# Composing convolutions on eight cores: 32-row products as tiles of the array, second lifts on TensorE, and one feed-forward piece of 20 products

## The chip, the cores and the metric

One Trainium2 chip, 8 NeuronCores; each core takes 16 of the 128 batch elements and runs the same program. The time is the device time of the slowest core in microseconds.

## The reference

The input x is 128 x 32 x 512, with a style vector of 64 per batch element. Two blocks follow each other, each with four modulated 1D convolutions (32 channels, 3 taps) and a feed-forward network over the 512 positions:

```python
out = x
for i, typ in enumerate(('same', 'upsample', 'same', 'downsample')):
    out = _layer(out, style, weights[i], biases[i], mod_w[i], mod_b[i], typ)
# in _layer: the weights are scaled by the style and demodulated
s = style @ mw.T + mb
weight = SCALE * w * s[:, None, :, None]
demod = lax.rsqrt(jnp.sum(weight * weight, axis=(2, 3)) + EPS)
# block 0: a gated network, H = 512, I = 1376; block 1: 16 heads, 32 -> 128 -> 32, on permuted positions
x = x + _L0_ffn_ref(_L0_cond_ref(x, cond_512, ...), L0_ffn_w_gate_up, L0_ffn_w_down)
x = x + _L1_ffn_ref(_L1_cond_ref(x, cond_512, ...), L1_ffn_up, L1_ffn_down, L1_ffn_perm)
```

All in float32.

## The kernel before

**Composing.** The four convolutions of a block (L = 0 or 1) are linear between their biases, so each core multiplies them together for each of its 16 samples into one filter, the taps, and applies that by `convolve` (L851). Composing has three steps in two halves of 8 samples (256 columns): `STEPS` lists them as (half, step), so that n = 0, 1 are the first steps, 2, 3 the second, 4, 5 the third. `step` issues the products of a step (L555; L561, L562; L570 to L572), `step_end` those whose output has only 32 rows (L590, L593), and `keep` copies the results from PSUM to SBUF on VectorE and scales them by the style (L616, for the third step L614). Float32 products stand in the trace as two records each. `step` n waits until `keep` n - 2 is done.

**Styles ahead of it.** `style_products` gives the modulation of all layers; `styles` on VectorE forms it, squares it and the weights (L376 to L389); `first_sums` and `style_sums` (L363, L355) add up the squares; `demodulation` (L410 to L413) turns them into inverse roots with a refinement, first for one layer, whose factor the first step's `seeds` need (`first_matrix`, L527), then block by block, between the `keep`s of VectorE. `second_lifts` on GpSimd (L500 to L509) builds the matrices of the second step for both blocks from the weights. `style_rows` (L371) spreads one factor over all rows, and `last_factors` (L534) makes it the scale of the third step. `keep_warm` (L1025) issues products of 128 columns on zeros: `WARM_UPS` = (6, 3, 5) of them at three places.

**Order.** Everything is written out by hand as one instruction list an engine, held together by semaphores: `sync` from L938 (inputs, then the pieces of the feed-forward weights, then `shift_taps`, L631, which copies the taps shifted for each half, then the residual), `gpsimd` from L980, `tensor` from L1053, `scalar` from L1204, `vector` from L1260. On TensorE the steps of block 1 stand between products of `net_products` (L657), a small copy of block 0's network for the edges, whose values VectorE works out in `net_values` (L743 to L802), and the convolutions of block 0. The last `step` of block 1 stands just ahead of the feed-forward.

**Feed-forward of block 0.** The 1376 inner columns are cut into 11 pieces, `FCH`: ten of 128 and the last of 96. Each float32 operand is split into a high and a low part, a matrix product is high x high, low x high and high x low (`three`, L924 to L926), of 512 columns each. `gate_up` makes 2 x 4 x 3 products a piece, ScalarE applies SiLU (L1232), VectorE multiplies by the second half (L1309) and splits, `down` multiplies on two pieces later. ScalarE (`piece_high`) and GpSimd (`piece_low`, L920) split the weights. GpSimd starts on them when the net values are complete.

## Time and profile before

| what | value |
|---|---|
| median of 3 runs | 176.68 us (176.61 to 177.24) |
| the profiled execution, its time | 176.62 us |
| its span on the slowest core | 174.8 us |
| spans of the 8 cores | 173.3 to 174.8 us |
| mean granted TensorE clock of the cores | 0.980 to 1.000 |
| TensorE busy (products) | 165.1 us, 94% of the span |
| VectorE, ScalarE, GpSimd busy | 77.1, 52.2, 76.5 us |

The span is the time from the first to the last instruction of a core. Busy times of matmuls overlap one another in the pipeline; the spacing of their starts tells what one costs. The clock is given as a share of 2.4 GHz.

### The profile page before, as it was taken

To read this page: it belongs to the slowest core of one execution; us is meant where nothing else is said; L and a number is where in the kernel's file an instruction comes from. 1 tells how busy PE (TensorE), PEld (TensorE's weight loads), DVE (VectorE), ACT (ScalarE), POOL (GpSimd) and SP (SyncE) were. 2 spreads that over 40 slices of the span, in tenths; PEclk is the share of its full clock that TensorE was granted. 3 is DMA by queue.
4 is the path that set the end of the run, shared out by engine and by line. 5 is a ranking of instruction groups with operands and counts; after the bars stand their busy time and mean duration, and the time that the engine had idled before them with its cause. 6 is when DMAs were issued, how large, how long until landed. Compare 5 with 4: busy or idle time off the path is not lost.

```text
span 174.8 us, 2467 instructions; the slowest of 8 cores (173.3 to 174.8 us)
## 1 busy us (share of the span) xinstructions
PE 165.1 (94%) x928; PEld 133.9 (77%) x928; DVE 77.1 (44%) x196; ACT 52.2 (30%) x92; POOL 76.5 (44%) x85
## 2 busy tenths in 40 slices
PE   6599989999999999999999999999999999999980
PEld 6498658889788888888888888887788899976520
DVE  7767989156514421304040404324263385483550
ACT  6332295005214314417131313110600000527740
POOL 8487880009933484391625446960020000450053
PEclk9858999999999999999999999999999999999999
DMA  4589937844499975315030000000016437360023
GB/s 103 172 241 292 296 115 192 226 199 119 113 266 333 246 281 181 115 65 180 11 128 0 0 0 0 0 4 0 0 40 195 118 107 179 96 202 33 0 84 156
DMA packets 15243, 22.24 MB, mean 127 GB/s; under 512 B 1824, under 2 KB 10656, under 8 KB 14976
## 3 DMA queue, kind: packets, MB, share of 16 engines
q1 hardware_dynamic: 10912, 12.98, 25.4%
q10 hardware_dynamic: 3680, 7.01, 12.8%
q0 software_dynamic: 640, 2.10, 3.5%
q8 instruction: 7, 0.11, 0.3%
q14 instruction: 4, 0.03, 0.0%
HBM read 15.01 MB, written 3.15 MB: 104 GB/s over the span
## 4 chain that ended last, share of the span: by engine, by line
PE 85%; DVE 6%; DMA 2%; ACT 2%; issue 1%; POOLq 1%; POOL 1%; ACTq 0%; SPq 0%; DVEq 0%
PE bank L925 17%; PE bank L926 17%; PE bank L924 17%; PE bank L851 11%; PE bank L1151 5%; PE bank L657 3%; DMA style<-in_style 2%; PE bank L561 2%; PE bank L1166 2%; PE bank L562 2%; PE bank L1025 1%; ACT z_hi L872 1%; DVE taps L614 1%; PE bank L555 1%; PE bank L1182 1%
## 5 line engine op out<-in xcount | busy, mean ns | idle before, releaser
L920 POOL TENSOR_TENSOR u_lo<-raw,u_hi 128x1024 fp32r<-128x1024 f32 (+1 forms) x11 | 26.5, 2414 | 43.6 <-ACT d_hi L914 30.4
L1309 DVE TENSOR_TENSOR hid<-hid,bank 128x512 f32<-128x512 f32 (+1 forms) x11 | 7.6, 687 | 57.2 <-PE bank L926 57.2
L926 PE MATMUL bank<-z_hi,u_lo 128*128 128x512 f32 (+1 forms) x84 | 32.7, 390 | 0.0
L924 PE MATMUL bank<-z_hi,u_hi 128*128 128x512 f32 (+1 forms) x84 | 32.7, 389 | 0.0
L925 PE MATMUL bank<-z_lo,u_hi 128*128 128x512 f32 (+1 forms) x84 | 32.7, 389 | 0.0
L851 PE MATMUL bank<-taps,xin 128*126 128x128 f32 (+1 forms) x192 | 23.4, 275 | 0.0
L851 PEld LDWEIGHTS bank<-taps,xin 128*126 128x126 f32 (+1 forms) x192 | 22.4, 190 | 0.7 <-issue 0.4
L925 PEld LDWEIGHTS bank<-z_lo,u_hi 128*128 128x128 f32 (+1 forms) x84 | 15.6, 185 | 3.6
L924 PEld LDWEIGHTS bank<-z_hi,u_hi 128*128 128x128 f32 (+1 forms) x84 | 15.6, 185 | 3.5
L926 PEld LDWEIGHTS bank<-z_hi,u_lo 128*128 128x128 f32 (+1 forms) x84 | 15.6, 185 | 3.5
L1232 ACT ACTIVATE hid<-bank 128x512 f32<-128x512 f32 (+1 forms) x11 | 6.6, 598 | 37.9 <-PE bank L926 33.7
L924 PE MATMUL bank<-d_hi,hid_hi 128*128 128x512 f32 (+1 forms) x44 | 17.2, 390 | 0.0
L925 PE MATMUL bank<-d_lo,hid_hi 128*128 128x512 f32 (+1 forms) x44 | 17.2, 390 | 0.0
L926 PE MATMUL bank<-d_hi,hid_lo 128*128 128x512 f32 (+1 forms) x44 | 17.1, 389 | 0.0
L914 ACT ACTIVATE u_hi<-raw 128x1024 fp32r<-128x1024 f32 (+1 forms) x11 | 11.4, 1036 | 18.0 <-PE bank L926 10.9
L920 POOL TENSOR_TENSOR d_lo<-raw,d_hi 128x512 fp32r<-128x512 f32 (+1 forms) x11 | 14.1, 1285 | 0.0
L1012 POOL DMA_INDIRECT picked<-x_columns,pcol_i x4 | 4.0, 1006 | 22.7 <-DMA x_columns<-columns 21.8
L817 ACT ACTIVATE rows<-bank 6x512 fp32r<-6x512 f32 x4 | 2.3, 587 | 34.0 <-PE bank L678 33.9
L1253 ACT ACTIVATE hid<-bank 128x512 f32<-128x512 f32 x16 | 8.3, 604 | 6.6 <-PE bank L1166 6.6
L924 PEld LDWEIGHTS bank<-d_hi,hid_hi 128*128 128x128 f32 (+1 forms) x44 | 8.3, 188 | 1.8
L925 PEld LDWEIGHTS bank<-d_lo,hid_hi 128*128 128x128 f32 (+1 forms) x44 | 8.3, 188 | 1.7
L926 PEld LDWEIGHTS bank<-d_hi,hid_lo 128*128 128x128 f32 (+1 forms) x44 | 8.3, 188 | 1.7
(163 smaller groups left out, 240.2 us busy)
## 6 DMA issues: line engine op xcount, KB each, us to landing
raw<-in_gu ACTq DMA_DIRECT2D x7, 512.0 KB, 5.2
raw<-in_dn ACTq DMA_DIRECT2D x7, 256.0 KB, 5.8
raw<-in_gu SPq DMA_DIRECT2D x3, 512.0 KB, 8.4
taps<-taps SPq DMA_DIRECT2D x8, 192.0 KB, 3.4
taps<-taps SPq DMA_DIRECT2D x4, 288.0 KB, 3.3
xin<-in_xc SPq DMA_DIRECT2D x1, 1024.0 KB, 7.8
res<-in_xr SPq DMA_DIRECT2D x1, 1024.0 KB, 5.4
x_rows<-res SPq DMA_DIRECT2D x4, 256.0 KB, 2.0
```

Source lines behind the costliest of these rows:

```text
L657: last = MM(dst.rearrange("p g s n -> p (g s) n"), bd[:, l * KT + k, :], src.rearrange("p g s n -> p (g s) n"), start=(n == 0), stop=(n == ...
L851: last = MM(dst[0:n], xin[:, b, 1 + s:1 + s + n], taps[:, J * (1 - s):J * (2 - s), CH * b:CH * (b + 1)], start=(bb == 0 and s == 1), stop= ...
L914: last = nc.scalar.activation(high, src, ACT.Copy)
L920: last = G.tensor_tensor(low, src, high.bitcast(F32), ALU.subtract)
L924: MM(dst, a_hi, b_hi, start=first, stop=False)
L925: MM(dst, a_hi, b_lo, start=False, stop=False)
L926: return MM(dst, a_lo, b_hi, start=False, stop=final)
L1012: G.indirect_dma_start(picked[:, q, :], None, x1_columns, bass.IndirectOffsetOnAxis(ap=pcol_i[:, q:q + 1], axis=0)).then_inc(N.picked, 16)
L1151: last = MM(perm_banks[part][:, own], gather[:, j, P * q:P * (q + 1)], (z_hi, z_lo)[part][:, j, own], start=(hh == 0 and j == 0), stop=(hh ...
L1232: nc.scalar.activation(hid[0:m, c % 2, :], pair(c)[0][0:m, :], ACT.Silu).then_inc(S.act_done, 1)
L1253: nc.scalar.activation(hid1[:, h, :], head_banks[h % len(head_banks)][:, :], ACT.Gelu).then_inc(N.act_done, 1)
L1309: V.tensor_tensor(hid[0:m, c % 2, :], hid[0:m, c % 2, :], pair(c)[1][0:m, :], ALU.mult).then_inc(S.mul_done, 1)
```

## The change

- **Piece of 96.** Piece 6 (`SHORT`) is now the one of 96 columns. Its first product's weights hold its 96 gate columns and the last 32 of its up columns; the second's hold the high and the low part of the other 64 side by side, so 8 products do for 12. VectorE adds the two halves of that result.
- **Steps.** The second step's two products over 32 rows and the third step's products of small tiles run on 32 rows of the array, each two of them in different row groups and different banks. For this `keep` writes the first step's end twice, at rows 96 to 127 (`h1b`) and 0 to 31 (`h1c`). First steps are issued ahead of both ends.
- **Second lifts.** A small table comes first on ScalarE's queue (`early_in`); GpSimd spreads it (3 operations), TensorE makes the lifts of both blocks (6 products of 64 columns ahead of the steps, 5 behind the first ends, L = both), ScalarE copies them (`keep_lifts`, 3 copies a block).
- **Styles.** ScalarE squares the weights (`Square`), VectorE adds those of the first layer, GpSimd all of them; ScalarE takes the root and the sum straight from PSUM. VectorE keeps the reciprocals, GpSimd takes over the refinement and the layer factors. `keep` of block 1's first half comes ahead of that of block 0's last step.
- **Loads and clears.** One transfer for the style table; the constants behind the inputs; several clears move to later places or get smaller. `WARM_UPS` = (6, 1).

```diff
 FF = 1376
-FCH = [(c, min(P, FF - c)) for c in range(0, FF, P)]
-NF = len(FCH)
+NF = math.ceil(FF / P)
...
+SHORT, SHORT_ROWS = 6, FF % P
+REST = P // 2
+FCH = [(P * c, P) for c in range(SHORT)] + [(P * SHORT, SHORT_ROWS)]
+FCH += [(P * c + SHORT_ROWS, P) for c in range(SHORT, NF - 1)]
 GATE_UP = 2 * J
...
+def second_lifts(pe, part):
...
+    for a in (range(AHEAD), range(AHEAD, N_REACH))[part]:
+        last = MM(lift_products[:, a].rearrange("p l o -> p (l o)"),
+                  spread[own_rows, a].rearrange("p q o -> p (q o)"), w2, start=True, stop=True)
+    if part == 1:
+        last.then_inc(products_ready, 1)
+def last_second_lifts(pe):
...
+    for a in range(N_LAST):
+        last = MM(last_products[KT * CH:P, a].rearrange("p l o -> p (l o)"), last_spread[own_rows, a], w2,
+                  start=True, stop=True)
+    last.then_inc(products_ready, 1)
...
+    pool.wait_ge(weights_squared, 2)
+    G.tensor_tensor(wide_sum[:], wio[:, :, 0, :], wio[:, :, 1, :], ALU.add).then_inc(squares_added, 1)
+    pool.wait_ge(squares_added, 1)
+    some, rest = (x.unsqueeze(2).to_broadcast([P, BLOCKS, J, CH]) for x in (wide_sum[:], wio[:, :, 2, :]))
+    G.tensor_tensor(wsq[:], some, rest, ALU.add).then_inc(squares_added, 1)
...
+def style_root(act, b, first):
...
+    src, dst = (b[:, 0:TB], first_dj[:]) if first else (by_layer(b), dj[:])
+    nc.scalar.activation(dst, src, ACT.Sqrt, bias=eps[:, 0:1]).then_inc(roots, 1)
+    to = first_va[:] if first else va[:]
+    nc.scalar.activation(to, src, ACT.Copy, bias=EPS).then_inc(summed, 1)
...
+def reciprocals(dve, block):
+    dve.wait_ge(roots, 2)
+    y = dj[:, layers_of(block), :]
+    V.reciprocal(y, y).then_inc(inverse, 1)
+def demodulation(pool, block):
...
+    G.tensor_tensor(t, y, y, ALU.mult).then_inc(refined, 1)
+    pool.wait_ge(refined, done + 1)
+    G.tensor_tensor(t, t, v, ALU.mult).then_inc(refined, 1)
+    pool.wait_ge(refined, done + 2)
+    G.tensor_scalar(t, t, -0.5, 1.5, ALU.mult, ALU.add).then_inc(refined, 1)
+    pool.wait_ge(refined, done + 3)
+    G.tensor_tensor(y, y, t, ALU.mult).then_inc(demodulated, 1)
...
     if st == 1:
         pe.wait_ge(X.lift2, N_LIFT2)
-        pe.wait_ge(lift2_padded, L + 1)
-        la, lb = (x.rearrange("p a b -> p (a b)") for x in (lift2a[L][:], lift2w[L][:]))
-        for c0, at in ((0, 0), (3 * CH, HN)):
-            MM(a[:, at:at + HN], la[:, c0:c0 + P], h1a[:, half], start=True, stop=False)
-            last = MM(a[:, at:at + HN], lb[:, c0:c0 + P], seeds[L][:, half], start=False, stop=True)
...
+        b = second_bank(L, hh)
+        MM(a[:, 0:HN], la[:, 0:P], h1a[:, half], start=True, stop=False)
+        MM(b[:, 0:HN], la[:, KT * CH:KT * CH + P], h1a[:, half], start=True, stop=False)
+        MM(a[:, 0:HN], lb[:, 0:P], h1b[L][:, half], start=False, stop=True)
+        last = MM(b[:, 0:HN], lc, h1c[:, half], start=False, stop=True)
         last.then_inc(X.lifted, 1)
     if st == 2:
         if L == 0:
...
-        MM(a[:, 0:HN], lift3b[L][:, 0:P], h2b[:, half], start=True, stop=True)
         MM(a[:, HN:2 * HN], lift3a[L][:, 0:P], h2a[:, half], start=True, stop=False)
-        MM(a[:, HN:2 * HN], lift3b[L][:, P:2 * P], h2b[:, half], start=False, stop=True)
...
+        k = slice(CH, 2 * CH)
+        MM(a[0:CH, HN:2 * HN], lift3b[L][k, P:P + CH], h2b[k, half], start=False, stop=False)
+        k = slice(0, CH)
+        MM(b[last_rows(L, n), 0:HN], lift3a[L][k, P:P + CH], h2a[k, half], start=True, stop=True)
+        MM(a[:, 0:HN], lift3b[L][:, 0:P], h2b[:, half], start=False, stop=True).then_inc(X.lifted, 1)
...
 def last_rows(L, n):
     hh, st = STEPS[n]
-    at = CH * hh if (L, st) in SIDE_BY_SIDE else P - CH if st == 0 else 0
+    at = CH * hh if (L, st) != (1, 2) else 0
...
 def step_end(pe, L, n):
...
+    hh, k = n, slice((KT - 1) * CH, KT * CH)
+    half = slice(hh * HN, (hh + 1) * HN)
+    MM(first_end(L, hh), lift1[L][k, P:P + CH], seeds[L][k, half], start=True, stop=True).then_inc(sems[L].lifted, 1)
...
+    if (L, st) == (0, 0):
+        dve.wait_ge(first_made, hh + 1)
+    else:
+        dve.wait_ge(X.lifted, n + 1)
...
-    tiles = {0: ((h1a, a, 0, full), (h1b[L], a, HN, own)), 1: ((h2a, a, 0, full), (h2b, a, HN, full)),
+    from_end = (bank[4], 0) if L == 0 else (a, HN)
+    tiles = {0: ((h1a, a, 0, full), (h1b[L], *from_end, own), (h1c, *from_end, own)), 1: ((h2a, a, 0, full), (h2b, second_bank(L, hh), 0, full)),
...
     for dst, src, at, r in tiles:
+        if (L, st) == (0, 0) and dst is h1b[L]:
+            dve.wait_ge(X.lifted, 2)
...
+    if c == SHORT:
+        rest = raw[:, c % RAWS, J * P:n].rearrange("p (j m) -> p j m", j=J)
+        at = 0 if up_part is u_hi else REST
+        pairs = u_hi[:, c % UBUFS, J * P:].rearrange("p (j m) -> p j m", j=J)[:, :, at:at + REST]
+        return (raw[:, c % RAWS, 0:J * P], up_part[:, c % UBUFS, 0:J * P]), (rest, pairs), down_parts
...
     def _(sp):
-        sp.dma_start(style[:, 0:WIO], d["style"][:, 0:WIO]).then_inc(style_in, 16)
-        sp.dma_start(style[:, WIO:STYLE_COLS], d["style"][:, WIO:STYLE_COLS]).then_inc(squares_in, 16)
-        sp.dma_start(const[:], d["const"]).then_inc(const_in, 16)
+        sp.dma_start(style[:], d["style"]).then_inc(style_in, 16)
+        sp.wait_ge(first_in, 16)
+        sp.dma_start(lifts[0][:, LIFT3A:], d["lifts"][0][:, LIFT3A:]).then_inc(third_in, 16)
         sp.wait_ge(S.lift_in, 16)
-        sp.wait_ge(third_in, 16)
-        sp.dma_start(lifts[1][:], d["lifts"][1]).then_inc(N.lift_in, 16)
         for L in range(BLOCKS):
             sp.dma_start(compact[L][:], d["bd"][L]).then_inc(sems[L].net_in, 16)
+            if L == 0:
+                sp.dma_start(lifts[1][:], d["lifts"][1]).then_inc(N.lift_in, 16)
         sp.dma_start(ends[:], d["ends"]).then_inc(S.ends_in, 16)
         sp.dma_start(xin[:, :, 0:NBLK], d["xc"]).then_inc(S.x_in[0], 16)
+        sp.dma_start(const[:], d["const"]).then_inc(const_in, 16)
         for c in range(RAWS):
...
-        G.memset(turned[:], 0.0).then_inc(turned_cleared, 1)
-        G.memset(seeds[0], 0.0).then_inc(below_seeds, 1)
+        for part in range(3):
+            spread_tables(pool, part)
+        second_factor(pool)
+        add_squares(pool)
         for L in range(BLOCKS):
             G.memset(diag[L][:].bitcast(F32), 0.0).then_inc(below_diagonals, 1)
-        for L in range(BLOCKS):
-            second_lifts(pool, L, Link(pool, sems[L].lift2))
+        G.memset(h3[:, 2, :], 0.0).then_inc(taps_cleared, 1)
+        demodulation(pool, 0)
+        first_layers_factor(pool, 0)
+        diagonal(pool, 0)
+        demodulation(pool, 1)
+        first_layers_factor(pool, 1)
         first_matrix(G, pool, 1)
         first_ends(pool)
...
+                if c == SHORT and which == 1:
+                    for j in range(J):
+                        MM(dst, weight(u_hi, c, which, j), z_hi[:, j, :], start=(j == 0), stop=False)
+                        last = MM(dst, weight(u_hi, c, which, j), z_lo[:, j, :], start=False, stop=(j == J - 1))
+                    last.then_inc(ready, 1)
+                    continue
...
         style_products(pe, bank[4])
+        second_lifts(pe, 0)
+        first_sums(pe, bank[6])
+        second_lifts(pe, 1)
+        style_sums(pe, bank[5])
         keep_warm(WARM_UPS[1])
-        first_sums(pe, bank[6])
-        style_sums(pe, bank[5])
-        keep_warm(WARM_UPS[2])
-        for hh in range(2):
-            step(pe, 0, hh)
-            step_end(pe, 0, hh)
+        for do in step, step_end:
+            for hh in range(2):
+                do(pe, 0, hh)
+        last_second_lifts(pe)
         step(pe, 0, 2)
         step(pe, 0, 3)
         step(pe, 0, 4)
         style_rows(pe, 0, bank[6])
         step(pe, 0, 5)
-        step_end(pe, 0, 4)
...
+        act.dma_start(lifts[0][:, 0:LIFT3A], d["lifts"][0][:, 0:LIFT3A]).then_inc(S.lift_in, 16)
         act.wait_ge(idle_ready, 1)
         nc.scalar.activation(warm[:, 0:1], idle[0:PICK_ROWS, 0:1], ACT.Sqrt)
-        act.wait_ge(zeroed, 1)
+        square_weights(act)
+        style_root(act, bank[6], True)
+        style_tables(act)
+        style_root(act, bank[5], False)
+        for L in range(BLOCKS):
+            for which in range(2):
+                keep_lifts(act, L, which)
+        widen(act, 0)
+        group_factors(act)
+        act.wait_ge(zero_made, 1)
         for g in range(SUBS):
             nc.scalar.activation(rows[:, g, :], zero_raw[:], ACT.Copy)
         act.wait_ge(const_in, 16)
         nc.scalar.activation(pick[:], pick_raw, ACT.Copy).then_inc(consts, 1)
...
-        second_factor(dve, link)
-        demodulation_sums(dve, bank[5], False)
+        reciprocals(dve, 0)
         keep(dve, 0, 0)
         keep(dve, 0, 1)
-        demodulation(dve, link, 0)
-        first_layers_factor(dve, 0)
+        reciprocals(dve, 1)
         keep(dve, 0, 2)
         keep(dve, 0, 3)
-        demodulation(dve, link, 1)
-        first_layers_factor(dve, 1)
         last_factors(dve, 0, bank[6])
         keep(dve, 0, 4)
+        keep(dve, 1, 0)
         keep(dve, 0, 5)
-        keep(dve, 1, 0)
         keep(dve, 1, 1)
         net_values(dve, 0, link, 1)
...
+            if c == SHORT:
+                highs, from_lows = (r.rearrange("p (b n) -> p b n", b=GB) for r in (up_rows[0:REST, :], up_rows[REST:P, :]))
+                lows = xin[0:REST, 0:GB, 0:NBLK]
+                V.tensor_copy(lows, from_lows).then_inc(S.rest_added, 1)
+                dve.wait_ge(S.rest_added, 1)
+                V.tensor_tensor(highs, highs, lows, ALU.add).then_inc(S.rest_added, 1)
+                V.tensor_tensor(gate[REST:m], gate[REST:m], pair(c)[0][m:P, :], ALU.mult)
+                dve.wait_ge(S.rest_added, 2)
+                m = REST
+            V.tensor_tensor(gate[0:m], gate[0:m], up_rows[0:m, :], ALU.mult).then_inc(S.mul_done, 1)
...
-WARM_UPS = (6, 3, 5)
+WARM_UPS = (6, 1)
```

## Rows read from the trace of the kernel before

**Rows 1.** Spans and granted clocks of the cores

```profile
core 0: 174.8 us, clock 0.980
...
core 5: 173.4 us, clock 1.000
```

**Rows 2.** The page, section 4: shares of the chain that ended last, by engine

```profile
PE 85%; DVE 6%; DMA 2%; ACT 2%; issue 1%; POOLq 1%; POOL 1%; ACTq 0%; SPq 0%; DVEq 0%
```

**Rows 3.** The chain in order of time, 0 to 52: start us, us, what

```profile
1.19 4.03 DMA style<-in_style
...
9.14 2.24 PE bank L1025 x10
...
14.63 0.43 PE bank L561 x2
...
18.88 0.47 DVE dj L410
...
21.20 0.70 DVE last_scale L534
...
21.95 0.45 issue
...
25.51 0.70 PE bank L561 x2
...
47.72 0.43 PE bank L1041
...
50.67 0.23 PE bank L924
```

**Rows 4.** Windows, core 0, then core 1: busy us (count) by engine, PEclk, DMA

```profile
4.00:7.50 3.50, 1.69 (x40) 1.38 (x40) 2.69 (x9) 1.54 (x4) 1.13 (x4) 1.00 0.44 135
...
7.50:10.90 3.40, 2.87 (x14) 2.88 (x14) 2.90 (x11) 0.57 (x4) 2.95 (x7) 0.50 0.76 245
10.90:14.30 3.40, 3.40 (x11) 2.77 (x10) 1.55 (x5) 2.28 (x5) 2.95 (x7) 0.50 0.95 292
14.40:17.80 3.40, 3.40 (x17) 2.89 (x16) 2.92 (x9) 0.00 (x0) 2.27 (x6) 1.00 0.98 289
...
7.70:11.00 3.30, 3.30 (x16) 3.21 (x16) 2.99 (x9) 0.42 (x4) 2.85 (x7) 0.50 0.83 257
```

**Rows 5.** Timeline of TensorE, 20 to 32: start us, us, line, operation, shape, records

```profile
20.96 0.63 PE L593 MATMUL bank<-h,lifts 128*32 128x256 f32 x4
...
30.60 0.59 PE L572 MATMUL bank<-h,lifts 128*128 128x256 f32 x2
31.12 0.62 PE L593 MATMUL bank<-h,lifts 128*32 128x256 f32 x2
31.67 0.60 PE L851 MATMUL bank<-taps,xin 128*128 128x128 f32 x3
```

**Rows 6.** Single lines, L616 and L527: duration ns min/median/max, first and last start, forms

```profile
L616 DVE TENSOR_TENSOR h<-bank,tab x14: 414/424/430, 13.1 to 30.7; 128x256 f32<-128x256 f32 x12, 32x256 f32<-32x256 f32 x2
...
L527 POOL TENSOR_TENSOR second_seed<-lifts,tab x2: 611/612/613, 21.7 to 22.3; 96x256 f32<-96x256 f32 x2
```

**Rows 7.** Timelines of ScalarE (0 to 9) and VectorE (8 to 11.2, 26.5 to 27.2)

```profile
1.66 1.28 ACT L1206 ACT_TABLE_LOAD   x1 [1.66 <-PEq L1482]
...
8.40 0.25 DVE L410 RECIPROCAL first_dj<-first_dj 128x16 f32<-128x16 f32 x1 [0.28 <-ACT first_dj L397]
...
9.92 1.02 DVE L527 TENSOR_TENSOR h<-lifts,tab 96x256 f32<-96x256 f32 x2
...
26.83 0.26 DVE L746 TENSOR_TENSOR net_two<-net_two,bt 128x96 f32<-128x96 f32 x1
```

**Rows 8.** Single line, L1309: VectorE's multiplication in the feed-forward

```profile
L1309 DVE TENSOR_TENSOR hid<-hid,bank x11: 684/687/689, 53.5 to 125.7; 128x512 f32<-128x512 f32 x10, 96x512 f32<-96x512 f32 x1
```

**Rows 9.** Timelines of SyncE's queue (20 to 47) and GpSimd (24 to 47)

```profile
23.55 8.98 SPq L631 DMA_DIRECT2D taps<-taps  x12
...
38.92 2.37 POOL L920 TENSOR_TENSOR u_lo<-raw,u_hi 128x1024 fp32r<-128x1024 f32 x1 [13.15 <-DVE turned L802]
```

More of the change, by code:

```diff
@@ new lines, in add_first_squares, with add_squares @@
+        def add_first_squares(dve):
+            own = slice(2 * CH, 3 * CH)
+            dve.wait_ge(weights_squared, 1)
+            x = first_squares[own]
+            V.tensor_tensor(x[:, 0, :], x[:, 0, :], x[:, 1, :], ALU.add).then_inc(first_added, 1)
+            dve.wait_ge(first_added, 1)
+            some, rest = (x[:, k, :].unsqueeze(1).to_broadcast([CH, J, CH]) for k in (0, 2))
+            V.tensor_tensor(first_wsq[own], some, rest, ALU.add).then_inc(first_added, 1)
+        def add_squares(pool):
+            pool.wait_ge(weights_squared, 2)
[3 more added lines that the diff above has]
+            G.tensor_tensor(wsq[:], some, rest, ALU.add).then_inc(squares_added, 1)
```

280 lines of the change are left out of this document (160 added, 120 removed).

## The prediction

> **What bounds the kernel now.** I read the spans of the cores first: the slowest needs 174.8 us at a mean clock of 0.980, core 5 needs 173.4 at 1.000 [rows 1]. Then the shares of the chain that ended last: TensorE carries 85% of it, VectorE 6% [rows 2]. Then that chain in order of time [rows 3]. From 47.72 on it is TensorE alone, one product each 0.23 us. Before that it changes hands: the style transfer until 5.22, filler products from 9.14, the second lift from 14.63, VectorE from 18.88 to 25.5, then TensorE from 25.51. The windows show a second thing in the same stretch [rows 4]: on core 0 TensorE was busy for 1.69 of the 3.50 us up to 7.5, and then the granted clock was 0.50 (1.2 GHz) until 14.3. In that time it was busy 2.87 of 3.40 us, then 3.40 of 3.40, and after that the clock was 1.00 (2.4 GHz). On core 1 a stretch of 3.30 us without a pause stood before the rise. The sum is made against the profiled execution, 176.62 us, 1.8 more than its span of 174.8; it is 0.06 below the median of 176.68.
>
> **The feed-forward piece.** Piece 6 becomes the one of 96 rows. Its second half needs 8 products instead of 12, four fewer at 0.23: **-0.91**, in a stretch that is TensorE alone. VectorE gets a copy, an addition and one more multiplication of 512 columns there, each at most 0.69 [rows 8]: 2.1 us. They lie beside the 24 products of piece 7 (5.4 us), and what waits for them, the products of piece 8 and those over piece 6, comes behind these. If that cover were gone it would cost up to 2.1. The last piece grows from 96 to 128 rows: columns, not rows, set the products' durations, and its conversions run a piece ahead; nothing.
>
> **What a pair of small tiles costs.** A whole product of 256 columns takes 0.43 us, two records 0.216 apart. Two products of 32 output rows, issued as a pair, take 0.63, and one alone takes 0.62 [rows 5]: the two run fully side by side. The last whole record before them starts at 30.60 + 0.216, the tile at 31.12, its second record at 31.36, the next whole one at 31.67. So there is 0.31 on entering and leaving where whole ones follow at 0.216, and a pair within a row of whole products takes 0.64. The Trainium skill's TensorEngine Tiling (Array Packing), Key Properties, says that a change of tiling mode drains the engine; rows 5 agree, and without that drain each pair would be 0.43 and the sum over six pairs on the path 1.2 us lower. Rows 5 are of tiles in different columns. For different row groups no row shows it: the bounds are 0.64 (side by side) and 1.07 (one after the other). I take 0.64, since rows 5 are the same array split the other way.
> So a second step goes from four whole products (1.73) to two and a pair (1.50). A third step goes from three and its end (1.94, in block 0 with one pair of ends for two steps) to 1.50. The first steps of block 0 go from four whole to two and a pair of ends, also 1.50.
>
> **Up to the second step.** One style transfer instead of two: landed by 4.9, my estimate, against 5.22 (bounds 4.4 and 5.4; less is in flight beside it, but it is one piece). The squares move to ScalarE and GpSimd, and the first layer's sum goes from PSUM straight to the root; I estimate that the reciprocal starts at 7.4 instead of 8.40. From there to the seed's product is 1.52 as now (8.40 to 9.92 [rows 7]): first half ready at 9.35. The filler of 3 and 5 products shrinks to 1, so the first product starts at 9.4, where it is now 11.38 (9.14 + 2.24).
> That gain of 2.0 is mostly spent. At half clock the two products and the pair of ends are done at 12.3. Each half now needs three copies, not two, each 0.42 whatever its rows [rows 6], and the second waits for both ends: the first half is kept at 13.25. Behind the ends stand five new products of 64 columns (1.07 at half clock, results at 13.3), and ScalarE's two copies of them, 0.3 each: the second step starts at **14.0**, against 14.63. Block 1's copies, queued behind on ScalarE, end at 14.9, before step 3 needs their bank. The Trainium skill, same page, PSUM Bottleneck, warns that tiles speed the products and not what empties PSUM. Rows 6 agree; were it otherwise the second step could start at 12.4.
>
> **Second and third steps, with the clock as now.** Steps 2 and 3 end at 16.9. The product of row factors follows step 4 at 18.4, last_scale runs from 18.9 to 19.6 (0.70), and the 0.51 until the first copy is taken as it is (21.89 to 22.40, "issue" in rows 3). The demodulation that stood on VectorE between 18.88 and 21.20 is on GpSimd: from a reciprocal at 15.15, four operations of 64 columns and two factors at some 0.3 (a 256-column one is 0.61 [rows 6]) put block 1's factors at 17.1 and its seeds, 2 x 0.61, at 18.35. TensorE wants them at 20.15, a cover of 1.8. Block 0's diagonal is ready at 14.0, wanted at 18.4; GpSimd's spread tables end before 7, where the lifts wait for them.
> Then the copies: 20.1 to 21.2 (step 4), a wait until 21.75 for block 1's ends, three copies until 23.05, and step 2 of block 1 starts at 23.15 instead of 25.51. This gains 2.36. But VectorE still has step 5 (to 24.2) and block 1's other half (to 25.5, one copy more) ahead of the first net values, so these are ready at 26.25 instead of 27.09 [rows 7], and TensorE stands idle for 1.6 us: only **-0.84** is left. From there to the convolution TensorE sets the pace, 0.76 + 2 x 1.50 for the 4.53 of 27.14 to 31.67: **-0.76**. Block 1's last step behind the convolutions: **-0.35**. The shifts of taps, 8.98 us of issue [rows 9], start at 21.2, 2.3 earlier, and their first reader 1.5 earlier: their cover grows. SP's queue now waits for the small first load and has the constants behind the inputs; both are early by microseconds. GpSimd's first piece, waiting for the net at 38.92 and needed at 47.72 after 3.6 us of work, keeps its cover; the moved clears run in it.
> Sum: 0.84 + 0.76 + 0.35 + 0.91 = 2.86, so **173.8 us if the clock rises at 14.3 as now**.
>
> **The clock.** Seven of the eight filler products behind the style products go; six small lift products come. In the stretch of 4 to 7.5 TensorE then works some 1.4 us instead of 1.69, so I expect the fall of rows 4 on core 0 again, and on cores that escape it today. Ahead of the rise it now worked from 10.9 to 14.3 without a pause. With the change there is a pause from 13.3 to 14.0, and unbroken work starts at 14.0. If it takes as long again, the rise comes near 17.7. At half clock a step takes 2.85: step 2 ends at 16.85 and step 3 at 18.8 instead of 16.9. **+1.9**, and everything behind moves with it. Forecast: 176.62 - 2.86 + 1.9 = 175.6, its own range 174.8 to 176.3 by the landing of style.
>
> **Rivals.** (1) The clock costs nothing more: it rises by 14.3, 173.8, or never falls, and then the first steps end 1.6 earlier, 172.2. For: core 5 at 1.000 today. Against: less filler.
> (2) The clock stays low through steps 4 and 5 too, rising between 21 and 24.6: step 5 ends at 23.6 to 25.3 and not at 22.0: 177.0 to 178.6. For: the small products and pairs leave most of the array unused. Against: core 1's rise after 3.3 us of work.
> (3) Slower than before: **row groups do not run side by side**. Place: the pairs of the second and third steps. Price 0.43 each, twice that at half clock, for seven of eight (one lies in the idle 1.6 us): 3.6 on the forecast, 179.2. It decides from 0.15 us a pair, where 175.6 becomes 176.6. Against: rows 5. The Trainium skill's TensorE: Matmul & The Clock Gate, Part 3, says that tiles in different row groups overlap; no row of this case shows it.
> (4) What comes ahead of the steps does not do what it says: style lands at 5.4 (+0.5), or ScalarE's squares bring another table load of 1.28 [rows 7], hidden if it comes before the style: 176.2 to 176.9.
>
> **How the numbers follow.** Forecast 0.42, (1) 0.30, (2) 0.13, (3) 0.07, (4) 0.08. The range 172.7 to 177.3 leaves out (3), most of (2) and the low end of (1). About 0.5% (0.88 us) is what a measurement of this kernel can tell from no change. Faster by more (below 175.8): (1) and two thirds of the forecast, 0.57. Within it: the rest of the forecast, (4), the low end of (2), 0.31. Slower: 0.12.
>
> **What would show it.** Right: the feed-forward 0.9 shorter with 20 products in piece 6; granted clock 0.50 until past 17; step 2 near 14.0 behind ScalarE's copies; TensorE idle over 1 us before the second net product; records of a pair of row groups starting within 0.02 us of each other. Wrong: a clock of 1.00 by 14.3; four starts 0.2 apart in a pair; GpSimd's seeds later than step 5. It fails most easily by the moment of the rise.

## The result

The changed kernel is slower: 187.17 us (median of 4 executions, 183.86 to 188.41) against 176.96 for the kernel before on the same chip. The ratio of these medians is 1.058; by the two lower executions alone, 183.86 and 186.47, it is 1.046 (95% interval 1.033 to 1.060). Left out of every ratio, range and count in this document are five executions of 195.10 to 203.28 us, one of them of the kernel before (199.06), in which from two to all eight cores ran at a mean granted clock of 0.81 to 0.92, whatever the kernel. In the profiled execution of the changed kernel, 188.41 us, all eight cores are late, core 0 most. Its spans, as in [rows 1]:

```profile
core 0: 186.6 us, clock 0.991
core 1: 180.8 us, clock 0.991
...
core 3: 179.5 us, clock 0.933
...
core 7: 179.0 us, clock 0.943
```

Core 0 of before needed 174.8. Its mean clock of 0.991 here looks no worse than the 0.980 of before, and that is misleading. The records give the clock only from the first change that they hold, and on core 0 the first is a rise at 46.87 us. Ahead of it the column shows 1.00 while the products are spaced as at the low level. The chain in order of time, core 0 (start us, us, what), shows where the time went; it answers to [rows 3].

```profile
9.57 0.53 PE bank L1158 x2
10.11 1.71 PE bank L647 x4
...
43.18 4.50 PE bank L969 x24
...
52.72 2.65 PE bank L969 x24
```

The first gate product of the feed-forward, before and after, in the timelines of TensorE on core 0 (start us, us, line, operation, shape, records):

```profile
47.65 0.50 PE L1041 MATMUL bank<-z_hi,u_hi 128*128 128x512 f32 x1
...
60.26 0.58 PE L1181 MATMUL bank<-z_hi,u_hi 128*128 128x512 f32 x1
```

It starts 12.6 us later. (The 47.72 of [rows 3] is from the chain, which counts a product from the end of the one before it.) From there to the end of the span it is 126.3 us instead of 127.2. The same 24 records of the convolution take 4.50 us at 43.18 and 2.65 at 52.72; the rise at 46.87 lies within the first group. By this spacing the products up to 43 ran at 1.2 GHz, where the kernel before had 2.4 from 14.3 on. The tiles themselves, in the same timeline of the changed kernel:

```profile
14.79 1.19 PE L660 MATMUL bank<-h,lift2a 128*128 128x256 f32 x2 [0.77 <-ACT lift2c L448]
15.77 1.06 PE L661 MATMUL bank<-h,lift2a 128*128 128x256 f32 x2
16.76 0.79 PE L663 MATMUL bank<-h,lift2w 32*128 32x256 f32 x1
16.77 0.79 PE L664 MATMUL bank<-h1c,lift2c 32*128 32x256 f32 x1
...
17.92 1.22 PE L660 MATMUL bank<-h,lift2a 128*128 128x256 f32 x2
...
21.08 1.22 PE L672 MATMUL bank<-h,lifts 128*128 128x256 f32 x2
```

The two tiles of a pair start 0.01 us apart, so the row groups do work side by side. A second step takes 3.13 us (14.79 to 17.92) at 1.2 GHz.

What TensorE did in the meantime is seen best on core 3, whose records hold a fall at 8.77 and a rise at 32.66. Windows, TensorE only (us, busy us and records, PEclk, DMA share, GB/s), with the columns of [rows 4]:

```profile
5.40:8.80 3.40, 2.65 (x18) 1.00 0.94 243
9.00:12.40 3.40, 3.40 (x17) 0.50 0.95 248
12.40:15.80 3.40, 2.63 (x10) 0.50 0.94 305
15.80:19.20 3.40, 3.40 (x10) 0.50 1.03 305
19.20:22.60 3.40, 3.40 (x12) 0.50 0.58 184
22.60:26.00 3.40, 3.40 (x11) 0.50 0.01 2
26.00:29.40 3.40, 3.40 (x11) 0.50 0.61 176
29.40:32.70 3.30, 3.30 (x11) 0.51 0.49 119
32.70:36.00 3.30, 3.12 (x19) 1.00 0.78 217
```

From 15.8 to 32.7 TensorE is never idle, and the clock stays at 1.2 GHz. On core 0 of before, the last idle time ahead of the rise at 14.33 ended at 8.05, as its timeline shows (the bracket is the idle time before and its releaser):

```profile
8.05 1.09 PE L355 MATMUL bank<-sq,wsq 128*128 128x64 f32 x4 [0.54 <-DVE sq L389]
```

So 6.3 us of unbroken work stood ahead of the rise there, and 17 us do not bring it here. What differs is the kind of work: products on all 128 rows there, a mix of these and tiles of 32 rows here. The rest is about that.

### The profile page after: what moved, and what is told of

Its sections match the earlier page's. It is cut to its first block, busy times and chain, and to the rows that moved or that the text cites. A ratio compares the mean times of both kernels' runs of the same rounds, so it can differ in the third digit from the quotient of the medians.

```text
span 186.6 us, 2492 instructions; the slowest of 8 cores (179.0 to 186.6 us)
## 1 busy us (share of the span) xinstructions
PE 178.6 (96%) x932; PEld 138.9 (74%) x932; DVE 77.3 (41%) x191; ACT 55.0 (29%) x103; POOL 72.0 (39%) x80
## 4 chain that ended last, share of the span: by engine, by line
PE 90%; DVE 2%; issue 2%; DMA 2%; ACT 1%; POOL 1%; POOLq 1%; ACTq 0%; DVEq 0%
PE bank L1048 15%; PE bank L1050 15%; PE bank L1049 15%; PE bank L969 11%; PE bank L1289 4%; PE bank L775 4%; PE bank L663 2%; PE bank L678 2%; PE bank L660 2%; PE bank L1304 2%; PE bank L672 2%; PE bank L675 2%; PE bank L661 2%; PE bank L647 2%; DMA style<-in_style 2%
## 5 line engine op out<-in xcount | busy, mean ns | idle before, releaser
L1048 PE MATMUL bank<-z_hi,u_hi 128*128 128x512 f32 x80 | 31.1, 389 | 0.0
L1049 PE MATMUL bank<-z_lo,u_hi 128*128 128x512 f32 x80 | 31.1, 389 | 0.0
L1050 PE MATMUL bank<-z_hi,u_lo 128*128 128x512 f32 x80 | 31.1, 389 | 0.0
L969 PE MATMUL bank<-taps,xin 128*126 128x128 f32 (+1 forms) x192 | 25.2, 288 | 0.0
L969 PEld LDWEIGHTS bank<-taps,xin 128*126 128x126 f32 (+1 forms) x192 | 24.5, 204 | 0.4
L1050 PEld LDWEIGHTS bank<-z_hi,u_lo 128*128 128x128 f32 x80 | 15.0, 188 | 3.1
L1049 PEld LDWEIGHTS bank<-z_lo,u_hi 128*128 128x128 f32 x80 | 15.0, 188 | 3.1
L1048 PEld LDWEIGHTS bank<-z_hi,u_hi 128*128 128x128 f32 x80 | 15.0, 188 | 3.1
L1048 PE MATMUL bank<-d_hi,hid_hi 128*128 128x512 f32 (+1 forms) x44 | 17.1, 390 | 0.0
L1049 PE MATMUL bank<-d_lo,hid_hi 128*128 128x512 f32 (+1 forms) x44 | 17.1, 390 | 0.0
L1050 PE MATMUL bank<-d_hi,hid_lo 128*128 128x512 f32 (+1 forms) x44 | 17.1, 389 | 0.0
L1038 ACT ACTIVATE u_hi<-raw 128x1024 fp32r<-128x1024 f32 (+2 forms) x12 | 11.5, 967 | 16.7 <-PE bank L1050 8.3
L733 DVE TENSOR_TENSOR h<-bank,tab 128x256 f32<-128x256 f32 (+1 forms) x14 | 5.5, 419 | 11.7 <-PE bank L664 6.0
```

The lines of the kernel that those rows point to most:

```text
L733: last = V.tensor_tensor(dst[:, half].rearrange("p (b o) -> p b o", b=HB), src[r, at:at + HN].rearrange("p (b o) -> p b o", b=HB), factor( ...
L969: last = MM(dst[0:n], xin[:, b, 1 + s:1 + s + n], taps[:, J * (1 - s):J * (2 - s), CH * b:CH * (b + 1)], start=(bb == 0 and s == 1), stop= ...
L1038: last = nc.scalar.activation(high, src, ACT.Copy)
L1048: MM(dst, a_hi, b_hi, start=first, stop=False)
L1049: MM(dst, a_hi, b_lo, start=False, stop=False)
L1050: return MM(dst, a_lo, b_hi, start=False, stop=final)
```

## Experiments

Each batch ran on one chip with the kernel before beside it (medians 177.80, 176.88, 177.10 and 177.59). The time is that of the slowest of eight cores, so one core that lacks the clock sets it. I therefore also count the cores with a span above 180 us. The kernel before had none in 54 executions; the changed kernel had 27 of 32. "Whole" is a product that uses all 128 rows of the array, "fillers" are the whole products of zeros ahead of the steps.

**Fillers put back** into the changed kernel.

```
-WARM_UPS = (6, 1)
+WARM_UPS = (6, 3, 5)
...
                 second_lifts(pe, 0)
+                keep_warm(WARM_UPS[1])
                 first_sums(pe, bank[6])
                 second_lifts(pe, 1)
                 style_sums(pe, bank[5])
-                keep_warm(WARM_UPS[1])
+                keep_warm(WARM_UPS[2])
```

> The changed kernel with the filler products of before put back: six at the start, three after the first two lift products, five ahead of the first steps (the change has six and one). Nothing else is altered. Theory A (the fillers): the clock is missed because TensorE gets fewer whole-array products before the first steps; then core 0 shows the raised clock by about 15 us, the feed-forward part starts near 48 us and not 60.6, and the time is 175 to 178 us. Theory B (the tiles): the clock stays low because the second and third steps run as products of 32 rows; then nothing rises before the convolution, gate and up start at 60 to 62 us and the time is 186 to 189 us, with up to 1.2 us lost to five more fillers.

176.67, 185.22, 176.70 and 185.40 us. In the profiled one (176.67) every core has the clock by 14 us, though core 5 loses it again from 25.28 to 28.69. In the two good ones no core is above 174.9; in the other two a single core is at 183.4 and 183.6. Theory A holds for most cores, not for all.

**The kernel before with fewer fillers** (6, 0, 1).

```
-WARM_UPS = (6, 3, 5)
+WARM_UPS = (6, 0, 1)
```

> The kernel before with its fillers cut to 6, 0 and 1, and nothing else. Theory A: the clock stays at 1.2 GHz through the steps, the time goes up by 5 to 11 us, to 182 to 188. Theory B: whole-array products of the steps raise the clock by themselves, later by 2 to 4 us at most; the first step is not delayed, and the time is 176 to 179 us.

Ratio 1.000 (0.998 to 1.003), rises at 13.5 to 17.0 us in the profiled execution. Fewer fillers alone cost nothing when the steps are whole. Theory A alone is out.

**The changed kernel with whole second and third steps**, fillers (6, 1).

```
-                MM(a[:, 0:HN], lb[:, 0:P], h1b[L][:, half], start=False, stop=True)
-                last = MM(b[:, 0:HN], lc, h1c[:, half], start=False, stop=True)
+                MM(a[:, 0:HN], lb[:, 0:P], seeds[L][:, half], start=False, stop=True)
+                last = MM(b[:, 0:HN], lb[:, KT * CH:KT * CH + P], seeds[L][:, half], start=False, stop=True)
...
-                MM(a[0:CH, HN:2 * HN], lift3b[L][k, P:P + CH], h2b[k, half], start=False, stop=False)
...
+                MM(a[:, HN:2 * HN], lift3b[L][:, P:2 * P], h2b[:, half], start=False, stop=True)
+                MM(b[last_rows(L, n), 0:HN], lift3a[L][:, P:P + CH], h2a[:, half], start=True, stop=True)
...
```

The whole products do not read `h1c`, so VectorE also has one copy less behind each first step.

> The changed kernel with the second and third steps done by whole products of 128 rows, as the kernel before has them; the early styles, the lifts made on TensorE, the filler counts (6, 1), the first steps and the feed-forward piece stay as changed. Theory B: the clock rises in the composing steps at 14 to 18 us on most cores, and the time is 174 to 178 us. Theory A: the clock stays low all the same, and as each second step then takes four whole products in place of two and a pair, the time is 187 to 191 us.

179.43 to 179.82, rises at 17.9 to 20.4 us on every core. The whole steps bring the clock themselves, and nearly three quarters of the loss are gone (ratio 1.012 for 1.046). What is left is a rise 4 to 6 us later than the 14.3 of before. I put that down to the lift products of 64 columns and the pause ahead of the steps, which no run takes apart.

**The feed-forward piece alone** in the kernel before (the short piece moved to seventh place, 20 products; its hunks of the diff as they are), and the same again later.

> The kernel before with one part of the change alone: the short feed-forward piece of 96 columns is the seventh and takes 20 products in place of 24. The sum in the prediction gives 0.9 us less, 176.0 to 176.2 against 177.0. A rival: the two more operations that VectorE does for this piece hold up the gate and up of the piece after the next, and the gain is 0 to 0.3 us. Both theories on the clock leave the composing as it was: gate and up still start near 47.7 us.

> The kernel before with the feed-forward piece alone once more, on this chip, as what the run with nine fillers and the two with moved lifts are measured against: ratio to the kernel before 0.9925 in the earlier run, 0.990 to 0.996 expected.

Ratios 0.9925 (0.9894 to 0.9956) and 0.9944 (0.9917 to 0.9970): 1.3 and 1.0 us. The gain is not below the 0.9 forecast, so the two more operations of VectorE cost nothing that can be seen.

**Both undone**: whole steps and fillers (6, 3, 5). And the **tiles, fillers (6, 3, 5), with three fillers in TensorE's pause** ahead of the first second step (`keep_warm(3)` behind `last_second_lifts(pe)`).

> The changed kernel with both undone together: the second and third steps by whole products (as in the run with whole products alone, 179.7 us) and the fillers of before, 6, 3 and 5 (as in the run with the fillers alone, 176.7 us in two executions and 185 in two, each time with one core out of eight that kept the low clock). Theory A+B (either one raises the clock, the fillers sooner and the whole products as a second chance): all cores raised by 18 us, most at 13.5, no execution above 178.5 us, median 175.5 to 177.5. Theory A (fillers alone count): the odd core still misses, and about half of the executions are at 184 to 186 us.

> The changed kernel with fillers 6, 3, 5, its steps of 32 rows as changed, and three more fillers between the last lift products and the first second step, where TensorE waits 0.8 us for ScalarE's copies. If the pause of 0.8 us just ahead of the tiled steps is what costs the odd core its rise, no execution is above 178.5 us and the median is 175.5 to 177.5. If it is the tiles themselves, one core in some executions still ends at 183 to 184 us, as with the fillers alone.

Whole: 177.44 to 177.87, rises at 11.5 to 14.1, no core above 180 (a fourth execution, of 180.40, had a core of 178.5): ratio 1.005 by the three, half a per cent slower than before. Here eight fillers at the low clock stand ahead of the first steps; that they eat what the early styles gained is likely, not shown. Tiles: 176.02, 176.47 and 178.98; in the last, the profiled one, core 0 rose only at 19.12. Three executions are too few to say that filling the pause is enough.

**Narrow products in the kernel before**, with its fillers and with fewer.

```
+                own = slice(KT * CH, P)
...
-                    last = MM(a[:, at:at + HN], lb[:, c0:c0 + P], seeds[L][:, half], start=False, stop=True)
+                    last = MM(a[:, at:at + HN], lb[own, c0:c0 + P], seeds[L][own, half], start=False, stop=True)
...
+                k = slice(CH, 2 * CH)
...
-                MM(a[:, HN:2 * HN], lift3b[L][:, P:2 * P], h2b[:, half], start=False, stop=True)
+                MM(a[0:CH, HN:2 * HN], lift3b[L][k, P:P + CH], h2b[k, half], start=False, stop=False)
...
+                k = slice(0, CH)
-                last = MM(b[own, 0:HN], lift3a[L][:, P:P + CH], h2a[:, half], start=True, stop=True)
+                last = MM(b[own, 0:HN], lift3a[L][k, P:P + CH], h2a[k, half], start=True, stop=True)
```

> The kernel before, with its padded products cut to the 32 rows (or 32 rows and 32 columns) that hold something: the two such products of each second step and two of each third step. They stay in one row group after another, so at a given clock each takes the same time as before, and the fillers stay 6, 3, 5. If narrow products hold the clock down only where it is not up yet, the rise comes at 14.3 as before on most cores: 177 to 178.5 us, with an odd core that misses it now and then (183 to 185). If narrow products alone lower it, all executions are at 182 to 188 us.

> The kernel before with both: narrow products as in the run above, and the fillers cut to 6, 0 and 1, which alone changed nothing (ratio 1.000). If the loss needs both causes at once, this one, which has nothing else of the change, is at 182 to 188 us, with cores that rise only at 25 to 47 us. If something else of the change (the lifts on TensorE, the early styles, the pair side by side) kept the clock down, it stays at 177 to 179 us.

With all fillers: 179.53, 193.52, 195.17 and 193.54 us; four of 32 cores are at 191.5 to 193.4, the others at 176.1 to 178.3. The profiled execution is the one of 179.53, so none of the four late cores has a trace; their mean clocks of 0.901 to 0.908 mean at least 35 us at 1.2 GHz. With fewer fillers: 197.40, 189.12, 189.80 and 188.50, with seven of 32 cores at 186.6 to 195.6 (ratio 1.070, 1.066 to 1.074, by the three lower ones). Nothing else of the change is in these kernels but the order of the third step's products, and fewer fillers alone changed nothing. In the profile with fewer fillers, the execution of 197.40, core 5 and core 7 stand apart, though the mean clock in the column is 0.998 and more (spans of the cores, then windows of TensorE on core 7, whose first recorded event is a rise at 54.70):

```profile
core 5: 186.6 us, clock 0.999
core 6: 176.8 us, clock 1.000
core 7: 195.6 us, clock 0.998
```

```profile
16.60:20.00 3.40, 3.40 (x7) 1.00 0.96 275
20.00:23.40 3.40, 3.40 (x7) 1.00 0.80 312
...
47.20:50.60 3.40, 3.40 (x8) 1.00 0.00 0
50.60:54.00 3.40, 3.40 (x16) 1.00 0.00 0
54.70:58.10 3.40, 3.14 (x28) 1.00 0.00 0
```

No idle time for 37 us, down to seven records in 3.40 us where core 0 of before has 17 after its rise [rows 4], and no rise. The convolution, whole products one behind the other, starts at 50.76 on this core and at 42.97 on core 0 of the changed kernel, and both rise within it.

The two kernels also show what narrow products do not do. Six of the eight cores rose at 13.2 to 15.7, within the whole first steps or just behind them, and then kept the clock through all narrow products. The two others had done like work: core 5 began its first steps at 10.11 and core 4 at 10.15, and core 4 rose at 15.45, core 5 at 36.23. So which core misses the rise is chance as far as the traces show. Only seven of 32 cores are above 180 here against 27 of 32 in the changed kernel, where in the profile no core had the clock when its second steps began. Both parts are needed for the whole loss: little whole work ahead of the steps, so that no core has the clock by then, and tiles, with which it comes later than with whole products, on some cores only with the convolution.

The narrow products also missed their expected cost at the raised clock. Timeline of TensorE in the kernel with narrow products and all fillers, core 0:

```profile
14.98 0.70 PE L562 MATMUL bank<-h,lift2a 128*128 128x256 f32 x2
15.61 0.69 PE L563 MATMUL bank<-h,lift2w 32*128 32x256 f32 x2
16.24 0.70 PE L562 MATMUL bank<-h,lift2a 128*128 128x256 f32 x2
```

Each change between a whole and a narrow product makes the start of the next one 0.63 us away instead of 0.43. I had expected the same time as before; the cores with the clock end about 3 us later (spans of 177.1 on average, against 174.1 before on this chip).

**Rows or changes?** In one kernel each second step has its two whole products first and its two narrow ones behind; in the other the kernel before keeps whole products and gets tiny ones of 32 rows between those of block 0 (ten of them, not the 16 of the expectation).

```
+                MM(bank[7][k, 0:16], lift1[0][k, 0:CH], seeds[0][k, 0:16], start=True, stop=True)
```

> The kernel before with narrow products as in the run with narrow products (193.5 us, one or two cores of eight that lose the clock for good), but in each second step the two whole products come first and the two narrow ones behind them: one change of shape within a step in place of three. Theory S (the stops at changes of shape cost time and clock): a second step takes about 2.0 us in place of 2.5, the cores with the clock end near 175.5 to 176.5 and not at 177.5, and no or fewer cores lose it. Theory R (few active rows cost the clock): the step gets shorter all the same, but one or two cores still end at 185 to 193 us in most executions.

> The kernel before, its products whole, with 16 tiny products of 32 rows, 32 columns and 16 moving columns put between those of block 0's second and third steps (their result is used by nothing). The whole work stays, each tiny product adds two changes of shape. Theory S: block 0's steps take 2 to 6 us longer, and cores lose the clock, so that executions are at 183 us and above. Theory R: 178 to 182 us, all cores alike, with the clock up from about 14.3 us as in the kernel before.

Tiny tiles: 179.58 to 181.84 us and no core above 180.0 of 32. In the profiled one all cores have the clock by 14.3. The changes cost time (ratio 1.015, 1.009 to 1.021) and, in these 32 cores, not the clock; none of 32 against four of 32 speaks against theory S without excluding it. Grouped: 179.10, 185.16, 178.90 and 180.71; the second step takes 2.12 us instead of 2.51, and one core of 32 is at 183.3, against four with the same rows and more changes. Four and one of 32 can't be told apart. That narrow products can cost a core the clock is shown, by eleven of 64 cores here and none of 432 before. That it is their few rows agrees with both runs and is not shown; the products of the third step are cut to 32 columns of the array as well, and how much the stops add stays open.

**Where the fillers stand.** Moving the last lift products ahead of the style sums, with fillers (6, 3, 3), with whole products and with tiles; nine fillers in place of three in the kernel before with the piece; and the changed kernel with fillers spread (6, 8, 2, 3), again with tiles and whole:

```
                 style_products(pe, bank[4])
+                keep_warm(WARM_UPS[1])
+                first_sums(pe, bank[6])
                 second_lifts(pe, 0)
-                first_sums(pe, bank[6])
+                keep_warm(WARM_UPS[2])
                 second_lifts(pe, 1)
+                last_second_lifts(pe)
                 style_sums(pe, bank[5])
-                keep_warm(WARM_UPS[1])
+                keep_warm(WARM_UPS[3])
...
-                last_second_lifts(pe)
...
-WARM_UPS = (6, 1)
+WARM_UPS = (6, 8, 2, 3)
```

> The run with whole products and fillers, with the ten records of last lift products moved from behind the first steps to ahead of the style sums, and two fillers fewer (6, 3, 3), so that the first steps start as before the move. In that run TensorE waits about 0.8 us for ScalarE's copies between those products and the first second step, and the products themselves take 0.6 us there. If that wait is on the path: second step 1.0 to 1.4 us sooner, core spans 174.0 to 174.5, time 176.0 to 176.7 against 177.5 without the move. If the copies or the keeps of VectorE end it late all the same, no gain (177.3 to 177.7).

> The same move in the kernel that keeps the tiles of 32 rows, fillers (6, 3, 3). Executions in which all eight cores get the clock: 174.8 to 175.8 us (1 us under the 176.0 to 176.7 seen with tiles and fillers). If narrow products make a core miss the rise at random, some of the executions still are at 179 to 190 us, and more of them than with five fillers, since two whole-array fillers are gone; if the pause ahead of the second step was the cause, none is.

> The kernel before with the feed-forward piece alone, and nine fillers in place of three in the hole between the style products and the first sums (4.9 to 7.9 us), which stays idle from 6.1 us in the kernel before. If the clock that four cores of the kernel before get at 4 us is lost at 7.5 because TensorE stands idle there, these cores now keep it, the others rise by 10 to 11 us and not by 14.3, and the time is 0.5 to 1.5 us under that of the piece alone. If only the cores with an early rise gain, the slowest of eight is unchanged or up to 0.4 us later, since fillers at the low clock push the first sums back.

> The changed kernel with its tiles, and with 8 whole fillers straight behind the style products, 2 within the lifts and 3 ahead of the steps, all lifts ahead of the steps. In the run with moved lifts and tiles the cores that had the clock at 4 to 5.5 us and kept it had spans of 170.3 to 171.8 us, the others 181 to 185. In the kernel before with the piece and nine fillers there all eight cores rose at 4.5 to 6.3 us. If dense fillers alone decide, all eight rise here too and the time is 172.5 to 174 us, faster than every kernel so far. If the thin lift products or the tiles take the clock away again on a core now and then, executions lie at 174 or at 181 to 186 us.

> The same with the second and third steps by whole products. All eight cores rise at 4.5 to 6.3 us: 173.5 to 175 us, about 1 us over the tiles (0.1 us for each of four second steps, 0.3 for each of four third steps, less what is hidden), and no execution above 176.5. If cores miss the early rise here as well, they get it at 13 to 18 us, and the time is 176 to 178.5 us.

| kernel | us | ratio to before | cores above 180 us |
|---|---|---|---|
| moved lifts, whole, (6, 3, 3) | 179.67 to 180.38 | 1.015 (1.011 to 1.019) | 0 of 56 |
| moved lifts, tiles, (6, 3, 3) | 184.42 to 186.75 | 1.048 (1.043 to 1.054) | 25 of 48 |
| before + piece, (6, 9, 5) | 174.96 to 177.00 | 0.992 (0.989 to 0.995) | 0 of 88 |
| spread fillers, tiles | 179.28 to 181.12 | 1.015 (1.010 to 1.021) | 0 of 40 |
| spread fillers, whole | 175.15 to 175.78 | **0.987 (0.983 to 0.991)** | 0 of 32 |

Both forecasts for the moved lifts missed. With whole products 176.0 to 176.7 was expected and 180 came: the lifts and the style sums, all of 64 columns, stood in one row from 7.5 to 11.5 us (core 0), and the six cores without an early rise that lasted got the clock only at 18.4 to 20.9. The same lifts with eight and two whole fillers ahead of and between them let all eight cores rise at 4.2 to 6.4 and keep the clock: 175.31, just above the 173.5 to 175 expected. Number and place of the fillers are worth some 5 us between these two, by the ratios 1.015 and 0.987 on two chips. With tiles this does not hold. Core 7 of the run with spread fillers and tiles, TensorE only (its records: rise 4.73, fall 14.97, rise 32.04):

```profile
8.10:11.50 3.40, 3.40 (x32) 1.00 0.89 174
11.50:15.00 3.50, 2.53 (x15) 1.00 0.92 280
15.00:18.40 3.40, 3.40 (x11) 0.50 0.96 316
...
25.20:28.60 3.40, 3.40 (x13) 0.50 0.87 244
28.60:32.00 3.40, 3.40 (x12) 0.50 0.39 95
32.00:35.40 3.40, 3.40 (x22) 0.99 0.97 237
```

And the same core with whole products, where there is no fall:

```profile
8.10:11.50 3.40, 3.40 (x34) 1.00 0.95 241
11.50:15.00 3.50, 2.95 (x16) 1.00 0.99 265
15.00:18.40 3.40, 3.40 (x17) 1.00 0.98 311
...
25.20:28.60 3.40, 2.54 (x16) 1.00 0.68 184
```

Both have a pause between 11.5 and 15.0, but with tiles it is 0.97 us and not 0.55, as TensorE waits for the copy into `h1c`, so this pair does not tell whether the pause or the tiles let the clock fall. That it then stays low for 17 us of unbroken work is what the other runs show of tiles. On three more cores of the same execution (0, 3 and 4) the clock fell at 27.1 to 27.3 and rose at 30.5 to 30.7. There idle time is the rival. All three wait for VectorE until just ahead of the fall, as core 0 does in its timeline:

```profile
27.17 1.57 PE L775 MATMUL bank<-net_two,bd 128*128 128x108 f32 x6 [1.28 <-DVE net_two L864]
```

The four cores that kept the clock have the same wait of 1.28 us, so it is not enough by itself. A short fall is seen without tiles too (the piece again, core 3, 23.42 to 26.83).

The expected 172.5 to 174 us for tiles was not reached by any execution, though single cores got there (spans of 171.1 to 172.2 us for the four that kept the clock, against 172.1 to 173.5 with whole products). The count above 180 hides what is lost: nine of 40 cores, one to three in each execution, are at 177.5 to 179.3 with a mean clock near 0.945. What tiles gain on a core with the clock, about 1 us, is less than the 4 us and more by which such a core ends behind the slowest one with whole products (173.5). The version with whole products is 1.3% faster than the kernel before, and faster than the changed one. The piece alone gave 0.6 and 0.75% on two other chips, so the other parts of the change are worth about half a per cent in it, hardly clear of the noise.

## Why the prediction was wrong

- **The clock: wrong, and it is the failed step.** I wrote that unbroken work starts at 14.0 and "if it takes as long again, the rise comes near 17.7", for +1.9. That took any busy microsecond of TensorE to be as good as any other. Unbroken work did start (at 14.79 on core 0), and the clock rose to stay at 32.7 to 46.9; two cores had it at 25.6 and 26.6 and lost it again. With whole steps and nothing put back ahead of them it rose at 17.9 to 20.4, as forecast or up to 2.7 us behind. Core 0 loses 12.6 us up to the feed-forward, where the sum had this part come out even. The row was misread too: I wrote that TensorE worked from 10.9 to 14.3 without a pause, and it had no idle time from 8.05 on. With 6.3 us the same rule gives a rise near 20.3, still short of what came. (As it stands, 14.0 and 3.4 make 17.4 and not 17.7, which changes little.) Fewer fillers, which I gave as a reason for the delay, cost nothing by themselves (ratio 1.000) and much together with tiles: 27 of 32 cores above 180 us with (6, 1), two of 32 with (6, 3, 5). The Trainium skill's TensorE: Matmul & The Clock Gate, Part 1, says that it is time under work and not the number of products that brings the clock. The trace disagrees where part of the work is narrow: 37 us of it did not.
- **Rival 2** named the mechanism ("the small products and pairs leave most of the array unused") and was given 0.13, with a rise by 24.6 at the latest. Its end, 178.6 us, was 8.6 short of the median. What I held against it, core 1's rise after 3.3 us, was a row of products on all 128 rows.
- **Rival 3**, row groups one after the other: refuted, as the tiles of a pair start 0.01 us apart. The Trainium skill's TensorE: Matmul & The Clock Gate, Part 3, says that such tiles overlap, and the trace agrees. That the kernel was slower, as this rival said, had another cause.
- **Rivals 1 and 4** did not come: no core of the profile had the clock at 14.3, and the style table landed earlier than assumed.
- **The pair of tiles.** At the raised clock (spread fillers, core 1, timeline):

```profile
13.14 0.70 PE L660 MATMUL bank<-h,lift2a 128*128 128x256 f32 x2 [0.97 <-DVE h1c L733]
13.68 0.59 PE L661 MATMUL bank<-h,lift2a 128*128 128x256 f32 x2
14.20 0.48 PE L663 MATMUL bank<-h,lift2w 32*128 32x256 f32 x1
...
14.83 0.70 PE L660 MATMUL bank<-h,lift2a 128*128 128x256 f32 x2
15.37 0.59 PE L661 MATMUL bank<-h,lift2a 128*128 128x256 f32 x2
...
18.47 0.59 PE L672 MATMUL bank<-h,lifts 128*128 128x256 f32 x2
...
20.08 1.03 PE L647 MATMUL bank<-second_seed,lifts 96*128 96x256 f32 x4
```

  A second step takes 1.69 (13.14 to 14.83), where I had 1.50 and whole products take 1.73. Taking off the two whole products, 0.86, the pair costs 0.83 and not 0.64: inside the bounds of 0.64 and 1.07, but it leaves next to no gain. The first whole product behind a pair takes part in it: the next starts 0.54 after it (14.83 to 15.37) and not 0.43. In the third step (18.47 to 20.08, 1.61 for a forecast of 1.50) the pair costs 0.75. At 1.2 GHz a second step takes 3.13 and not the 2.85 of the sum.
- **Up to the second step.** Close, apart from two terms. Style landed at 3.55, not 4.9, but the reciprocal began at 7.23, near the 7.4: it follows the first sums. The first product came at 10.11 and not 9.4, since lifts and style sums at the low clock stood ahead of it; the second step at 14.79 and not 14.0, and as forecast behind ScalarE's copies (14.05 to 14.65).
- **GpSimd's factors** of block 1 came at 17.3 and its seeds at 18.6, against 17.1 and 18.35, and covered as said.
- **The hole of 1.6 us** ahead of the second net product was not there at the low clock, as TensorE itself was late. With tiles and the clock (spread fillers) it is 1.28 us, with whole products and the clock 0.86 us. What the forecast did not see is that such a hole can stand just ahead of a fall of the clock, as on three cores there.
- **The feed-forward piece**: -0.91 forecast; 1.0 and 1.3 measured, 0.8 in the profile of the changed kernel. Right.

## What to carry to other kernels

Where the clock is not yet up, a product that fills the array can be worth more than the smaller one that does the same arithmetic. Count, ahead of every expected rise, not busy time but what kind of products fill it, and give the start of a kernel whole products without holes before thin ones. Tiles belong behind the rise. With all eight cores waiting for the slowest, even a risk of one core in thirty can be dearer than a gain of 1 us (an estimate: it strikes every fourth execution, and the one seen with grouped products cost 6 us). Measure such a change with several executions, and read the spans of all cores.

## What was not expected of the hardware

- Unbroken work did not bring the clock: 37 us on one core, with narrow products between whole ones.
- A change between a whole and a 32-row product costs 0.2 us at 2.4 GHz (0.63 against 0.43), also where nothing but the shape changes.
- Once up, the clock stayed up through all narrow products on six of eight cores of the profile with narrow products and fewer fillers.
- In these profiles the clock column is 1.00 ahead of the first recorded event whatever the clock is. The spacing of the products tells it: the same 24 records take 4.50 or 2.65 us.
- Nine fillers in a hole of 3 us brought all cores of the kernel before with the piece to 2.4 GHz at 4.5 to 6.3 us instead of 10.8 to 14.2 on seven of eight, but the time fell by only 0.5 us against the piece alone (175.77 and 176.30 us on one chip, with intervals of the ratios that overlap). Two waits for VectorE take the place of slow products there, as TensorE's timeline of that run, core 0, shows:

```profile
10.52 0.70 PE L559 MATMUL bank<-h,lifts 128*128 128x256 f32 x2 [0.70 <-DVE h L531]
13.21 0.67 PE L565 MATMUL bank<-h,lift2a 128*128 128x256 f32 x2 [0.70 <-DVE h L620]
```
